# Written-out instruction orders for the first and last rounds of a two-network graph kernel

## What was changed

The rounds that start and end the program no longer come from ORDER. HEAD lists, for each engine, every step that stood ahead of ORDER's round for group 2 (four rounds, steps of groups 0 to 3), and TAIL those of its last three rounds and of what followed them (there the group is counted from the end, -1 is the last). Between them ORDER runs unchanged. The weight loads and splits (w0 to w9), the constants (const, setup, loads) become steps of these lists. The weights get a fifth staging tile (the second half of qk) and other places in the rotation, and the waits of group 0 that protect the staging tiles ask for the splits that each tile needs. ScalarE's V step also waits for the PV step of the group before.

```diff
+HEAD = {
+    "SP": [
+        ("ld_x", 0), ("w0", 0), ("w1", 0), ("w2", 0), ("ld_adj", 0), ("w3", 0), ("ld_adj", 1), ("ld_x", 1), ("w4", 0),
+        ("w5", 0), ("w6", 0), ("w7", 0), ("w8", 0), ("w9", 0), ("pth01", 0), ("ptl01", 0), ("pth00", 0), ("ptl00", 0),
+        ("pth11", 0), ("ptl11", 0), ("pth10", 0), ("ptl10", 0), ("ld_adj", 2), ("ld_x", 2), ("pth01", 1), ("pth00", 1),
...
+    "PE": [
+        ("S01", 0), ("S02", 0), ("T1b", 0), ("T1a", 0), ("QK2", 0), ("QK0", 0), ("QK1", 0), ("S00", 0), ("V0", 0), ("S03", 0),
+        ("V1", 0), ("S10", 0), ("S11", 0), ("S12", 0), ("S13", 0), ("T1b", 1), ("T1a", 1), ("QK2", 1), ("PV0", 0), ("QK0", 1),
+        ("V1", 1), ("V0", 1), ("OT0", 0), ("AT", 0), ("PV1", 0), ("WO0", 0), ("OT1", 0), ("S02", 1), ("WO1", 0), ("QK1", 1),
+        ("S01", 1), ("S00", 1), ("S03", 1), ("T2b", 0), ("T2a", 0), ("S11", 1), ("N01", 0), ("N02", 0), ("N00", 0), ("T1a", 2),
...
+    "ACT": [
+        ("w0", 0), ("xn1_0", 0), ("xn1_1", 0), ("w1", 0), ("w2", 0), ("T1b", 0), ("T1a", 0), ("w3", 0), ("w4", 0), ("QK2", 0),
+        ("w5", 0), ("w6", 0), ("w7", 0), ("QK0", 0), ("xn1_1", 1), ("QK1", 0), ("xn1_0", 1), ("V0", 0), ("w8", 0), ("x02", 0),
+        ("x03", 0), ("V1", 0), ("ph01", 0), ("x01", 0), ("x00", 0), ("ph00", 0), ("T1a", 1), ("x13", 0), ("T1b", 1), ("x12", 0),
...
+    "DVE": [
+        ("ln1_st", 0), ("ln1_ag", 0), ("const", 0), ("w0", 0), ("w1", 0), ("T1b", 0), ("T1a", 0), ("w2", 0), ("w3", 0),
+        ("ln1_st", 1), ("w4", 0), ("w5", 0), ("QK2", 0), ("ln1_ag", 1), ("w6", 0), ("w7", 0), ("QK0", 0), ("QK1", 0),
+        ("S02", 0), ("S03", 0), ("S00", 0), ("S01", 0), ("V0", 0), ("pl01", 0), ("V1", 0), ("S12", 0), ("r00", 0), ("S13", 0),
+        ("pl00", 0), ("T1a", 1), ("T1b", 1), ("w8", 0), ("S11", 0), ("S10", 0), ("pl11", 0), ("PV0.r", 0), ("PV0.n", 0),
+        ("PV0.o", 0), ("pl10", 0), ("r01", 0), ("QK0", 1), ("w9", 0), ("OT0", 0), ("PV1.r", 0), ("PV1.n", 0), ("PV1.o", 0),
+        ("QK2", 1), ("WO0", 0), ("OT1", 0), ("WO1", 0), ("ln2_st", 0), ("ln2_ag", 0), ("QK1", 1), ("V0", 1), ("ln1_st", 2),
+        ("V1", 1), ("S02", 1), ("ln1_ag", 2), ("T2b", 0), ("T2a", 0), ("S00", 1), ("S03", 1), ("S01", 1), ("N01", 0),
...
+    "POOL": [
+        ("setup", 0), ("ln1", 0), ("loads", 0), ("ml", 0), ("xbo1", 0), ("ln1", 1), ("xbo0", 0), ("xbo0", 1), ("xbo1", 1),
+        ("mu", 0), ("ln2", 0), ("ln1", 2), ("xbo0", 2), ("xbo1", 2), ("gn0", 0), ("ln2", 1), ("ln1", 3), ("xbo1", 3),
+        ("xbo0", 3), ("ml", 1), ("gn1", 0), ("za1", 0), ("mu", 1), ("za0", 0), ("zb0", 0), ("zb1", 0), ("gn0", 1)],
+}
+TAIL = {
...
+    "PE": [
...
+        ("S11", -1), ("S13", -1), ("HL00", -2), ("U0", -2), ("HL01", -2), ("PV0", -1), ("C00", -2), ("C01", -2), ("OT0", -1),
+        ("PV1", -1), ("WO0", -1), ("OT1", -1), ("HTb", -2), ("HTa", -2), ("WO1", -1), ("N11", -2), ("N12", -2), ("N10", -2),
+        ("HL10", -2), ("T2a", -1), ("U1", -2), ("T2b", -1), ("HL11", -2), ("AT", -1), ("N01", -1), ("C10", -2), ("C11", -2),
+        ("N02", -1), ("N00", -1), ("HL00", -1), ("U0", -1), ("HL01", -1), ("C00", -1), ("C01", -1), ("HTb", -1), ("HTa", -1),
+        ("N11", -1), ("N10", -1), ("N12", -1), ("HL10", -1), ("U1", -1), ("HL11", -1), ("C10", -1), ("C11", -1)],
...
+FIRST, LAST = 2, 3
...
-        return [(step, first + ahead) for first in range(-AHEAD, NG + BEHIND) for step, ahead in ORDER[engine] if 0 <= first + ahead < NG]
+        rounds = [(step, first + ahead) for first in range(FIRST, NG - LAST) for step, ahead in ORDER[engine]]
+        return HEAD[engine] + rounds + [(step, NG + back) for step, back in TAIL[engine]]
...
-        s_wload = [sem(f"weight_in{i}") for i in range(4)]
+        s_wload = [sem(f"weight_in{i}") for i in range(5)]
         s_setup, s_setup_dve, s_carrier = sem("setup"), sem("setup_vector"), sem("carrier")
...
-        LOADS = ((0, 0), (1, 1), (2, 2), (3, 3), (4, 0), (5, 1), (6, 2), (7, 3), (8, 0), (9, 1))
+        LOADS = ((0, 2), (1, 3), (2, 1), (3, 0), (4, 2), (5, 3), (6, 1), (7, 0), (8, 4), (9, 0))
         STAGE_OF = dict(LOADS)
-        SPLIT_AFTER = {
-            "ACT": {"": (0,), "xn1_1": (1,), "T1b": (2, 3), "QK1": (4, 5), "QK0": (6,), "QK2": (7,), "V0": (8,), "V1": (9,)},
-            "DVE": {"ln1_ag": (0,), "T1b": (1, 2), "QK1": (3, 4), "QK0": (5,), "QK2": (6, 7), "V0": (8,), "V1": (9,)}}
...
                     prob[:, :, :].rearrange("p h q -> p (h q)")[:, 0:C * H],
-                    pp[:, :, :, :].rearrange("p s h q -> p (s h q)").bitcast(F32)[:, 0:C * H])[STAGE_OF[m]]
+                    pp[:, :, :, :].rearrange("p s h q -> p (s h q)").bitcast(F32)[:, 0:C * H],
+                    qk[:, 1, :, :, :].rearrange("p s c t -> p (s c t)").bitcast(F32)[:, 0:C * H])[STAGE_OF[m]]
             return flat.rearrange("p (c o) -> p c o", c=C)
...
         def wait_load(eng, m):
-            eng.wait_ge(s_wload[STAGE_OF[m]], 16 * (m // 4 + 1))
+            eng.wait_ge(s_wload[STAGE_OF[m]], 16 * len([k for k in range(m + 1) if STAGE_OF[k] == STAGE_OF[m]]))
...
                 p, n = g % 2, g // 2
-                if step == "ld_x":
+                if step[0] == "w":
+                    m = int(step[1])
+                    before = [k for k in range(m) if STAGE_OF[k] == STAGE_OF[m]]
+                    if before:
+                        sp.wait_ge(s_wlo, before[-1] + 1)
+                    sp.dma_start(staged(m), w_d[m].rearrange("(c p) o -> p c o", p=P)).then_inc(s_wload[STAGE_OF[m]], 16)
+                elif step == "ld_x":
                     for j in range(G):
...
                     if g == 0:
-                        sp.wait_ge(s_wlo, NW)
+                        sp.wait_ge(s_wlo, 7)
                     sp.wait_ge(s_part[part][b], G * g + j + 1)
...
                     k = int(step[2])
+                    if g == 1:
+                        act.wait_ge(s_wlo, 9)
                     hi(step, g, qk[:, p, HI, 2 * k:2 * k + 2, :], 2 * T, "p (c t) -> p c t", c=2)
...
                     j = int(step[1])
+                    wait_filled(act, f"PV{j}", g - 1)
                     hi(step, g, v2[:, HI, j, :, 0:D], H, "p (h d) -> p h d", h=NH)
...
                     ge(act, s_turned[HI][b], 16 * (G * g + j))
+                    if g == 0:
+                        act.wait_ge(s_wlo, 6)
                     act.activation(pp[:, HI, hs, :], prob[:, hs, :], ACT.Copy).then_inc(s_part[HI][b], 1)
...
                     if g == 0:
-                        dve.wait_ge(s_wlo, 8)
+                        dve.wait_ge(s_wlo, 5)
                     ge(dve, s_part[LO][a // 2], G * g + j)
...
                     hs = slice(2 * b * C, 2 * (b + 1) * C)
+                    if g == 0:
+                        dve.wait_ge(s_wlo, 6)
                     dve.wait_ge(s_part[HI][b], G * g + j + 1)
...
                     ge(dve, s_out[p], 16 * n)
+                    if g == 0:
+                        dve.wait_ge(s_wlo, NW)
                     wait_filled(dve, step, g)
...
+
+            def load_constants():
                 for dst, src in ((bl_all[:, 0, :], bias_d[1]), (bl_all[:, 1, :], bias_d[2]), (bo_all[:, :], bo_d), (lna_all[:, :], lna_d[1]), (lnb_all[:, :], lnb_d[1])):
...
                         pool.dma_start(dst[:, c:c + 1], src[c * P:(c + 1) * P].rearrange("(p a) -> p a", a=1)).then_inc(s_cload, 16)
-                pool.wait_ge(s_cload, 16 * CONST_LOADS)
...
                 p = g % 2
-                if step in ("ln1", "ln2"):
+                if step == "setup":
+                    make_constants()
+                elif step == "loads":
+                    load_constants()
+                elif step in ("ln1", "ln2"):
                     rsqrt(step, g)
...
                     j = int(step[3])
+                    if g == 0:
+                        pool.wait_ge(s_cload, 16 * CONST_LOADS)
                     pool.wait_ge(s_xn1[j], g + 1)
...
                 run(step, g)
-                if g == 0 and step == "ln1":
-                    make_constants()
```

More of the change, by code:

```diff
@@ L112 @@
 }
+HEAD = {
[18 rows of a table added]
+        ("HTb", 1), ("HTa", 1), ("V1", 3)],
+    "ACT": [
[13 rows of a table added]
+        ("OT1", 2), ("HTb", 1), ("HTa", 1)],
+    "DVE": [
[20 rows of a table added]
+    "POOL": [
[3 rows of a table added]
+}
+TAIL = {
[17 rows of a table added]
+    "ACT": [
[14 rows of a table added]
+    "DVE": [
[25 rows of a table added]
+    "POOL": [
[4 rows of a table added]
+}
+FIRST, LAST = 2, 3
 SPLIT_JOBS = (["T1a", "T1b", "QK0", "QK1", "QK2", "V0", "V1",
@@ L118 @@
 CONST_LOADS = 5 + 2 * C
-AHEAD = max(ahead for steps in ORDER.values() for _, ahead in steps)
-BEHIND = -min(ahead for steps in ORDER.values() for _, ahead in steps)
 def build(nc, x_d, adj_d, w_d, bias_d, bo_d, lna_d, lnb_d, out_d):
@@ L330, in _ @@
                 run(step, g)
[L331 to L334, removed]
             for p in range(2):
@@ L474, in _ @@
         def _(act):
[L475 to L478, removed]
             def hi(job, grp, out, cols, pattern=None, **kw):
```

(22 more changed lines are left out.)

## What the kernel has to compute

```python
h = jnp.maximum(_layernorm(x, axis=-1), 0.0)
q, k, v = h @ Wq.T, h @ Wk.T, h @ Wv.T + bv          # 12 heads of 32
scores = q k^T * scale + (adj + adj)                  # per head
p = softmax(where(any(scores != 0, -1), scores, -inf)); p = nan_to_num(p)
x = x + (p v) @ Wo.T + bo
h = jnp.maximum(_layernorm(x, axis=-1), 0.0)
for l in range(2):
    u_left = h (h @ W_left[l].T)^T / sqrt(384); u_right = h (h @ W_right[l].T)^T / sqrt(384)
    u = u_left on and above the diagonal of adj, u_right * triu(adj, 1)^T below it
    attention = exp(u) * adj / (row sum + 1e-10)
    h = relu(layer_norm(attention @ (h @ W_lin[l].T + b_lin[l])) * ln_a[l] + ln_b[l])
x = x + h
```

## Where the time went without the edit

| what | value |
|---|---|
| median of three runs | 1526.22 us (1525.73 to 1530.09) |
| profiled execution | 1526.11 us, span 1524.4 us |
| TensorE matmuls busy | 1454.8 us, 95% of the span, 14528 instructions |
| VectorE busy | 1217.8 us, 80% |
| ScalarE busy | 897.9 us, 59% |
| GpSimd busy | 504.8 us, 33% |
| DMA | 89.18 MB, mean 59 GB/s |

### Profiler output for the unedited kernel

The page is one execution under the profiler, slowest core; times in us unless marked ns, Lnnn a source line. Parts: engine busy times, 40 slices in busy tenths (PEclk is TensorE's granted clock), DMA queues, the critical chain, the costliest instruction groups (busy, mean ns, idle before and its releaser), DMA issues.

```text
span 1524.4 us, 40191 instructions
## 1 busy us (share of the span) xinstructions
PE 1454.8 (95%) x14528; PEld 1419.3 (93%) x14528; DVE 1217.8 (80%) x4559; ACT 897.9 (59%) x2027; POOL 504.8 (33%) x926
## 2 busy tenths in 40 slices
PE   4699999999999999999999999999999999999884
PEld 4599999999999999999999999999999999999873
DVE  5578888888888888888888888888888888888753
ACT  4556665556666556666555666655566665566531
POOL 4113433233334233343323333333333342333322
PEclk9799999999999999999999999999999999999896
DMA  6232222222221223222222232122332322223200
GB/s 209 53 57 57 67 42 59 48 64 67 57 62 42 57 57 64 59 65 48 55 50 60 67 57 67 42 57 50 64 67 57 54 49 54 58 65 57 53 11 11
DMA packets 235682, 89.18 MB, mean 59 GB/s; under 512 B 206832, under 2 KB 235248, under 8 KB 235488
## 3 DMA queue, kind: packets, MB, share of 16 engines
q1 hardware_dynamic: 234912, 85.63, 26.8%
q0 software_dynamic: 576, 0.99, 0.3%
HBM read 23.66 MB, written 12.58 MB: 24 GB/s over the span
## 4 chain that ended last, share of the span: by engine, by line
PE 93%; DVE 2%; ACT 1%; DMA 1%; issue 1%; POOL 1%; SPq 0%; DVEq 0%; POOLq 0%; ACTq 0%
PE bank L342 81%; PE bank L348 4%; PE bank L419 4%; PE bank L407 2%; PE bank L426 1%; DMA pT<-prob_parts 1%; DMA pT<-w 1%; PE bank L438 0%; ACT prob L507 0%; SPq L323 0%; DMA x_sb<-x 0%; DVE weights L570 0%; ACT prob_parts L515 0%; ACT work L556 0%; ACT weights L478 0%
## 5 line engine op out<-in xcount | busy, mean ns | idle before, releaser
L342 PE MATMUL bank<-h,weights 128*128 128x256 f32 x3456 | 431.5, 282 | 2.9 <-DVE h L749 2.9
L342 PEld LDWEIGHTS bank<-h,weights 128*128 128x128 f32 x3456 | 418.1, 190 | 3.7 <-issue 3.6
L507 ACT ACTIVATE prob<-prob,rmin 128x128 f32<-128x128 f32 x768 | 244.0, 392 | 4.3 <-DVE rmin L664 4.3
L342 PE MATMUL bank<-weights,h 128*128 128x384 f32 x1152 | 227.8, 342 | 0.0
L342 PE MATMUL bank<-hA,weights 128*128 128x256 f32 x1728 | 220.4, 284 | 1.4 <-DVE hA L594 1.4
L485 ACT ACTIVATE n<-bank 128x512 fp32r<-128x512 f32 x192 | 114.2, 595 | 182.1 <-PE bank L342 181.0
L342 PEld LDWEIGHTS bank<-hA,weights 128*128 128x128 f32 x1728 | 213.3, 191 | 1.7 <-DVE hA L594 1.7
L342 PEld LDWEIGHTS bank<-weights,h 128*128 128x128 f32 x1152 | 194.6, 188 | 6.3
L594 DVE TENSOR_TENSOR n<-bank,n 128x512 fp32r<-128x512 f32 x192 | 129.1, 686 | 58.6 <-ACT n L485 58.1
L808 POOL TENSOR_SCALAR less_mean_gnn<-mv_gnn 128x2 f32<-128x2 f32 x64 | 32.8, 513 | 428.1 <-DVE mv_gnn L599 428.1
L664 DVE CUSTOM_DVE_ANT_0 prob<-bank,adj_sb 128x128 f32<-128x128 f32 x768 | 170.9, 287 | 0.1
(11 more groups left out here) (109 smaller groups left out, 2455.8 us busy)
## 6 DMA issues: line engine op xcount, KB each, us to landing
x_sb<-x SPq DMA_DIRECT2D x32, 384.0 KB, 3.2
out<-x SPq DMA_DIRECT2D x32, 384.0 KB, 2.7
adj_sb<-adj SPq DMA_DIRECT2D x32, 128.0 KB, 2.1
pT<-prob_parts SPq DMA_TRANSPOSE x256, 2.8
x<-w SPq DMA_DIRECT2D x3, 576.0 KB, 4.7
pT<-w SPq DMA_DIRECT2D x3, 576.0 KB, 6.0
prob<-w SPq DMA_DIRECT2D x2, 576.0 KB, 8.0
prob_parts<-w SPq DMA_DIRECT2D x2, 576.0 KB, 6.3
```

Of the source, the lines that this page charges most:

```text
L342: mm = pe.matmul(out, lhsT, rhs, start=(n == 0), stop=(n == len(pairs) - 1))
L507: e = act.activation(prob[:, a * C + h // HC, :], prob[:, a * C + h // HC, :], ACT.Exp, bias=rmin[:, j, h:h + 1], scale=-1.0)
```

## Forecast, written ahead of the run

The prediction took TensorE to bound the kernel nearly everywhere between the two ends. From 1526 us it took 12 us for the head and 3 us for the tail, about 1511 us, with a range of 1501 to 1519.

## Measured

About level: a run takes 0.48% less time than it did.

The changed kernel takes 1518.13 us (median of 6 runs, 1517.22 to 1519.11) against 1525.57 us before (6 runs, 1523.36 to 1530.09), a ratio of 0.9952 with a 95% interval of 0.9938 to 0.9966. It is faster by 7.4 us, or 0.5% (5.2 to 9.5 us by the interval). The profiled span is 1516.6 us against 1524.4 us.

A forecast was written before the change was run, and what follows sets the result against it.

The forecast's parts named there:

- TensorE bounds the middle, so the head's gain reaches the end unshortened: Long middle: TensorE busy 1217.65 of 1218.20 us and order kept, so what the start gains should reach the end whole.
- The head gains 12 us: PV at 39 us, the second layer's transposes at 60 us: Program start: PV near 39 instead of 49.33 us, second layer's transposes near 60 instead of 71.93, worth 12 us.
- The first projection, at 13.20 us, stays where it is: Start of TensorE's timeline: the projection behind the first load, norm and transposes, at 13.20 us, was to stay.
- The constants' wait of 6.62 us, PV's of 7.99 us and the norm's of 5.21 us are what is to be had: TensorE's waits at the start, before V, first PV and second layer's transposes; the change was to attack all three.
- The score drains wait for five splits instead of eight: Program start: score drains were to wait for five weight splits, not eight; part of the 12 us, no own size.
- V, the next transposes and a QK step stand ahead of PV to fill its wait: TensorE's order at the start: these steps were to fill the first PV's 7.99 us wait; part of the 12 us.
- The fifth tile frees prob and the parts early: Weight staging at the start: fifth tile and rotation were to free these buffers early; part of the 12 us.
- The tail gives 3 us, by HL01 moved behind U0: Last two groups: U0's chain to C0 starts about 1.7 us earlier under waits of 3.82 and 3.77; 3 us in all.
- A weight that arrives late blocks the drains and costs 8 us: Start, way to slower: VectorE's split blocks score drains, second transposes slip some 8 us, about 1531 us; slower given 0.03.

## Looking back

### Why the prediction was right in its direction, and where its steps missed

The forecast was 1511 us (1501 to 1519), faster; measured 1518.13 us against 1525.57 us, a ratio of 0.9952. The direction held. The range held by 0.9 us only, for the gain is 7.4 us where 15 us were forecast. **The main cause of the gain is the start of the program**: with the written-out start alone and the old end the kernel took 1519.95 us, 0.9974 of before (0.9965 to 0.9983), which is about 4 of the 7.4 us; with the written-out end alone it took 1523.45 us, 0.9991 (0.9982 to 1.0001), which is not resolved. In the trace the first score drains (VectorE's first work on the scores) begin at 29.91 instead of 37.59 us, the graph network's first projections at 66.08 instead of 74.90 us, and the first group's HT transposes (behind the graph network's first layer) at 95.02 instead of 102.52 us. A second trace of the old start has the first two at 35.52 and 73.20 us, so some 2 us of these differences may lie in the one trace of before and not in the change.

- *TensorE bounds the middle, so the head's gain reaches the end unshortened.* Nearly. Of 7.50 us at the first group's HT step 5.94 us are left at the 29th's. The first round behind the head loses 0.65 us, where a PV waits 0.62 us for its turned probabilities. The other 0.9 us come in small steps over 27 groups; a second trace with the same start and middle loses only 0.2 us there, and one with the old start 0.7 us, so they aren't shown to come from the change.
- *The head gains 12 us: PV at 39 us, the second layer's transposes at 60 us.* The mechanism was right and this term too large: PV came at 43.26 us, the second layer's transposes at 63.62 us, and 7.5 us were gained by the HT step, about 4 us in time with the start alone. The largest part of the miss that was found is an order on ScalarE that I had read over: the third QK drain stands behind the next group's normed tile, which waits 2.23 us for GpSimd, so the scores start at 28.51 us. With these two steps swapped they start at 26.46 us and the projections 2.5 us earlier, though the time (1517.62 us, ratio 0.9950) is not resolved from the changed kernel's. The head's projections took 8.76 us in this trace, at a mean granted clock of 0.71, where before they took 7.83 us (5.53 and 2.30); a second trace of the same start has 7.99 us at 0.79, so this is not the order's doing alone.
- *The first projection, at 13.20 us, stays where it is.* It started at 13.58 us. But the second trace of the old start has it at 11.46 us, behind a wait of 1.36 us for VectorE's drain. In the changed kernel this wait is 3.15 us, as VectorE first waits 2.52 us for the bias rows, makes the constants, and splits two weights. With nothing changed but the constants made early in the kernel before, the first projection started at 13.07 us. So they cost some 1.6 us at this point, which the forecast put at nothing.
- *The constants' wait of 6.62 us, PV's of 7.99 us and the norm's of 5.21 us are what is to be had.* The waits can't be added up, since each stands behind VectorE's list. Making the constants early in the kernel before removed the 6.62 us, left a wait of 10.79 us in the next place and the time where it was (1525.45 us, ratio 1.0003). In the changed kernel, where two weight splits and the next group's late load no longer stand ahead of the score drains, making the constants late again costs 5.2 us by the projections, and the time is 1521.19 us (ratio 0.9980). With the two splits alone put back in front the projections start 2.0 us later.
- *The score drains wait for five splits instead of eight.* True of the semaphore and of no effect: VectorE's own list still has the first eight splits ahead of the first score drain (the eighth starts at 23.79 us, the drain at 29.91 us). What changed in front of it is that the splits of weights 8 and 9 stand behind it, the constants start at 8.26 instead of 26.54 us, and the next group's norm statistics at 16.19 instead of 32.27 us.
- *V, the next transposes and a QK step stand ahead of PV to fill its wait.* Not borne out for QK: with PV moved ahead of it the projections start 0.3 us earlier, not later, and the time is 1517.24 us (ratio 0.9954). QK's 18 matmuls take 4.18 us in that place, at a granted clock of 0.50, and PV starts at 43.26 us behind them instead of at 40.51 us.
- *The fifth tile frees prob and the parts early.* Wrong reason. It frees SyncE's queue. Without it the last weight's load waits for the split of the weight before it, and the turns of the probabilities queue up behind it from 34.51 to 39.41 us; the kernel takes 1522.29 us, ratio 0.9980 (0.9971 to 0.9990), so more than half of the gain is lost with this one tile.
- *The tail gives 3 us, by HL01 moved behind U0.* The last group does gain 3.0 us between its HT step and the one before it, and the waits ahead of C0 fell from 3.82 and 3.77 us to 2.77 and 1.76 us; with the same end behind the old start they are 3.60 and 2.50 us, so how much of this is HL01's place stays open. But the first written-out round lost 1.1 us, with a PV that waits 0.88 us, so about 2 us are net in this trace. The end alone took 0.9991 of before (0.9982 to 1.0001), which doesn't settle its worth. In that round SyncE issues the load of the last adjacency between the turns of the first and the second probabilities; here the issue took 1.19 us (from 1379.55 us) and the remaining turns started at 1380.83 us. In three traces with the same end it took 0.37 to 0.81 us, no PV waited, and the round was as long as before (44.89 and 44.85 us). So the loss is no fixed cost of the order. That the slow issue makes it stays open: in the kernel without the fifth tile the PV waited 0.55 us beside an issue of 0.37 us.
- *A weight that arrives late blocks the drains and costs 8 us*, the way to a slower kernel, didn't happen in the changed kernel. Without the fifth tile a late load did cost time, through the queue of transfers and not through VectorE's drains.

### What to carry to other kernels

Where every engine runs a fixed list, a wait shown on the busiest engine need not be what its removal is worth (a wait of 6.62 us removed here gave nothing): look at the list of the engine that releases it, for what stands ahead of the releasing instruction, and move that. A queue that issues transfers is such a list too; a staging buffer more can be worth its room because a load no longer holds up unrelated transfers behind it. Filling a wait with later work need not pay: here the work was done at a reduced clock (4.18 us instead of 2.36 us for 18 matmuls) and ran over the end of the wait. And a single trace may be off by 1 to 2 us in such marks: compare two traces with the same start before a difference of that size is given a cause.

### What the runs showed of the hardware

Two of GpSimd's small instructions took five times as long beside VectorE's weight splits. GpSimd's timeline of the changed kernel (start, microseconds):

```profile
5.84 0.23 POOL L923 TENSOR_SCALAR less_mean_ln<-mv_ln 128x2 f32<-128x2 f32 x1 [0.83 <-DVE mv_ln L719]
...
22.73 1.24 POOL L923 TENSOR_SCALAR less_mean_ln<-mv_ln 128x2 f32<-128x2 f32 x1 [3.55 <-DVE mv_ln L719]
24.03 1.19 POOL L924 TENSOR_SCALAR spread_ln<-mv_ln 128x2 f32<-128x2 f32 x1
```

and VectorE's in the same stretch:

```profile
22.55 1.33 DVE L727 SCALAR_TENSOR_TENSOR weights<-pT,weights 128x1152 fp32r<-128x1152 f32 x1
23.79 1.35 DVE L727 SCALAR_TENSOR_TENSOR weights<-x,weights 128x1152 fp32r<-128x1152 f32 x1
```

The same instruction on 128x2 elements takes 0.23 us alone and 1.24 us when it starts within a split, and each of the two ends within 0.1 us of a split's end. Together they lengthen by 2 us (1.24 and 1.19 less twice 0.23) the chain on which the normed tile waits, and behind it the drain that holds up the scores. The Trainium skill (SBUF — State Buffer, sections "Who interferes with whom" and "Summary: rules for kernel authors") states that a VectorE instruction with two SBUF inputs contends with a GpSimd instruction that reads SBUF, and that the later one fully blocks; this trace agrees, with 1.24 against 0.23 us.

Which of the two starts first differs between traces of the same start. In the trace of the kernel before, the norm's last GpSimd instruction and VectorE's first weight split (1.36 us) both start at 7.43 us, and the GpSimd instruction takes 1.41 us; in the trace of the kernel with the old start and the written-out end it starts at 6.90 us, 0.02 us ahead of the split, and takes 0.20 us. The first transposes start at 10.32 and 8.58 us (1.2 us of this by that instruction, most of the rest by x, which landed 0.54 us later), and the difference is still there at the graph network's projections (74.90 and 73.20 us).

TensorE's granted clock after the waits of the start also showed itself: 18 QK matmuls took 4.18 us at 39.27 us, behind waits of 1.51 and 2.61 us, and 2.36 us at 44.28 us. By the stretches the granted clock was 0.52 from 40 to 44 us, its lower level of 1.2 GHz nearly throughout, and 1.00 from 44 to 48 us.
